# Stage changes with one meeting of the engines, ScalarE clearing semaphores, and TensorE and VectorE in place of GpSimd in the middle attention stages

**Trace summary.** One profiled execution on the slowest core, in us unless ns is written; L12 is line 12 of the kernel. 1 busy time (PEld: TensorE's weight loads), 2 busy tenths in 40 slices (PEclk: granted clock), 3 DMA queues, 4 the chain that ended last, 5 costly groups with the idle time before them and its releaser, 6 DMA issues. The chain is left out here.

```text
span 6595.6 us, 91710 instructions
## 1 busy us (share of the span) xinstructions
PE 3932.2 (60%) x18682; PEld 2794.3 (42%) x18682; DVE 4832.1 (73%) x15281; ACT 3410.6 (52%) x8351; POOL 3986.8 (60%) x3584
## 2 busy tenths in 40 slices
PE   5877788888849976665443444266795610350076
PEld 2344566666636654443232222266794510340021
DVE  7788588999968766665756566488547777887797
ACT  0122377777768875554646344376542256126565
POOL 4774488888747767776777777300374057347556
PEclk9999999999969886665555555688897555555566
DMA  6100123232335554444566666699894555345453
GB/s 223 44 0 0 36 95 97 95 98 94 96 117 202 191 168 124 120 121 131 159 152 155 162 185 181 204 333 336 295 336 151 183 188 185 107 139 193 149 154 119
DMA packets 434809, 1008.72 MB, mean 153 GB/s; under 512 B 107516, under 2 KB 112639, under 8 KB 434620
## 3 DMA queue, kind: packets, MB, share of 16 engines
q1 hardware_dynamic: 322100, 853.19, 37.2%
q0 software_dynamic: 107712, 151.92, 10.4%
q10 hardware_dynamic: 4808, 1.72, 0.1%
HBM read 519.97 MB, written 493.43 MB: 154 GB/s over the span
## 5 line engine op out<-in xcount | busy, mean ns | idle before, releaser
L541 POOL DMA_INDIRECT xrow<-T,gidx x588 | 614.4, 1045 | 710.0 <-POOLq L564 508.8
L541 POOL DMA_INDIRECT r_X<-E,gidxb x392 | 427.9, 1092 | 151.0 <-issue 109.5
L1734 PE MATMUL r_psO<-bias_L_gnn_b_l,ones 1*128 1x512 f32 x200 | 203.4, 1117 | 434.6 <-ACT r_z L1772 434.6
L992 PE MATMUL psX<-mask,X 128*128 128x512 f32 x784 | 385.8, 615 | 96.3 <-DVE mask L1125 57.8
L1438 PE MATMUL r_psO<-bias_L_gnn_b_l,ones 1*128 1x512 f32 x400 | 275.4, 774 | 186.3 <-ACT r_xT L1467 186.3
L1005 PEld LDWEIGHTS psM<-wrel,eT 128*128 128x128 f32 x3136 | 366.4, 192 | 25.6 <-issue 25.6
L1005 PE MATMUL psM<-wrel,eT 128*128 128x128 f32 x3136 | 374.4, 275 | 0.0
L2251 PE MATMUL r_w_psX<-ownal,mside 128*128 128x4 f32 (+1 forms) x12 | 3.0, 352 | 580.0 <-PEq L564 580.0
L1056 ACT COPY eT<-psX 128x1024 f32<-128x1024 f32 x196 | 197.6, 1008 | 282.9 <-PE psM L1005 167.8
L1812 DVE SCALAR_TENSOR_TENSOR r_acc<-r_acc,sameb,r_X 128x128 f32<-128x128 f32 x588 | 207.3, 353 | 173.1 <-ACT r_X L1750 119.7
L1442 PE MATMUL r_psO<-wsage,r_xT 128*128 128x128 f32 x1600 | 331.1, 327 | 0.0
(11 more groups left out here) (441 smaller groups left out, 14406.3 us busy)
## 6 DMA issues: line engine op xcount, KB each, us to landing
T<-r_lin_out SPq DMA_DIRECT2D x100, 544.0 KB
AS<-r_acc SPq DMA_DIRECT2D x147, 256.0 KB, 2.9
T<-n_tout SPq DMA_DIRECT2D x50, 544.0 KB, 3.6
r_lin_nodes<-T SPq DMA_DIRECT2D x50, 544.0 KB
r_s_own<-T SPq DMA_DIRECT2D x100, 272.0 KB, 2.8
T<-r_s_tout SPq DMA_DIRECT2D x100, 272.0 KB, 2.1
r_fin_nodes<-T SPq DMA_DIRECT2D x50, 544.0 KB, 3.8
GS<-r_s_acc SPq DMA_DIRECT2D x98, 264.0 KB, 2.1
```

What stands on the lines that cost most here:

```text
L541: pool.indirect_dma_start(out=dst, out_offset=None, in_=table, in_offset=bass.IndirectOffsetOnAxis(ap=index, axis=0), bounds_check=last, o ...
L992: m = t.matmul(psX[:, half * 512:(half + 1) * 512], X[:, s.par * TS + k, :], mask[:, k % 2, half * 512:(half + 1) * 512], start=True, stop ...
L1734: t.matmul(psO[i % 2][q][:, :, :], ones[0:1, :], biases["L1_gnn_b_l1"][0:1, :, :], start=True, stop=False)
```

**Timings so far.**

- time, median of 3: 6607.96 us (6604.67 to 6611.7)
- the profiled execution's own time: 6597.53 us
- its span: 6595.6 us
- mean granted TensorE clock: 0.741 of full
- TensorE matmul busy: 3932.2 us (60%)
- VectorE busy: 4832.1 us (73%)
- ScalarE busy: 3410.6 us (52%)
- GpSimd busy: 3986.8 us (60%)

**Computes.**

```python
edge_index = jnp.stack([src, dst])          # N = 50000 nodes, D = 128, E = 25000 edges, all float32
x = _layernorm(x + _L0_gnn_ref(x, edge_index, edge_type_8, ...))   # relational layer: 8 edge types
x = _layernorm(x + _L1_gnn_ref(x, edge_index, ...))                # two mean-aggregation layers
x = _layernorm(x + _L2_gnn_ref(x, src, dst, edge_weight))          # three weighted propagations
x = _layernorm(x + _L3_gnn_ref(x, edge_index, ...))                # three attention convolutions

def _gat_conv(x, src, dst, W, a_src, a_dst, b, concat):   # src, dst with self-loops
    h = (x @ W).reshape(N, H, C)                          # 4 heads of 32; the last convolution 1 of 128
    e = jax.nn.leaky_relu(al_s[src] + al_d[dst], NEG_SLOPE)
    p = jnp.exp(e - segment_max(e, dst)[dst])
    z = segment_sum(p, dst)
    alpha = p / (z[dst] + 1e-16)
    out = segment_sum(h[src] * alpha[:, :, None], dst)
    return (out.reshape(N, H * C) if concat else out.mean(axis=1)) + b
```

**Change tried.** At the end of a stage the two further meetings go, and ScalarE clears the semaphores, ahead of its own work in the next stage; the next stage takes other semaphore numbers, and a set is handed out again only one stage later.

In the relational stage the residual sum goes from GpSimd to VectorE. The transposes have one PSUM buffer in place of two, and the freed bank holds copies of gamma and beta, which VectorE then reads from PSUM. The orders of all five engines are changed. Later stages also read gamma and beta from a copy in PSUM.

In the middle attention stages VectorE does the weighing of the gathered rows. The sum with the node's own part is no longer formed on VectorE: two scaled parts (`mean` and `z`) go to TensorE, which adds them in PSUM by two matmuls with the identity for each tile in place of one transpose. In the second of these stages the bias, which GpSimd added, comes by one more matmul per tile.

```diff
@@ -558,13 +558,16 @@
 
         def closing(sems, c):
 
-            nc.all_engine_barrier()
             for x in sems:
-                nc.sync.sem_clear(x)
-            nc.all_engine_barrier()
+                nc.scalar.sem_clear(x)
+            held.pop(0).close()
+            held.append(ctx.enter_context(ExitStack()))
+
+        held = [ctx.enter_context(ExitStack()) for _ in range(2)]
 
         def names(prefix, c, *keys):
-            out_ = [c.enter_context(nc.semaphore(prefix + k)) for k in keys]
+            home = ctx if c is ctx else held[-1]
+            out_ = [home.enter_context(nc.semaphore(prefix + k)) for k in keys]
             return out_
 
...
@@ -880,8 +883,10 @@
             mask = sb("mask0", [P, 2, R * P], fp32, c)
             psX = pb("psX", [P, R * P], c)
             psM = [pb(f"psM{i}", [P, 512], c) for i in range(2)]
-            psT = [pb(f"psT{i}", [P, TS * P], c) for i in range(2)]
+            psT = pb("psT", [P, TS * P], c)
             psO = [pb(f"psO{i}", [P, TS * P], c) for i in range(2)]
+            psR = pb("psR0", [P, 2, D], c)
+            gammarow, betarow = psR[:, 0, :], psR[:, 1, :]
             loaded = names("r0_", c, "own_loaded0", "own_loaded1")
             stored = names("r0_", c, "stored0", "stored1")
             kept = names("r0_", c, "sums_kept0", "sums_kept1")
...
@@ -926,7 +931,7 @@
                         sp.dma_start(node_rows(X1, s.n), res[s.par][:, TS:U, :]).then_inc(stored[s.par], 16)
                         sp.dma_start(slot_rows(X1, s.n), res[s.par][:, 0:TS, :]).then_inc(stored[s.par], 16)
 
-                    pipelined(sp, [(load, 1), (keep, 1), (store, -3)], ends=3)
+                    pipelined(sp, [(load, 2), (store, -2), (keep, 2)], ends=3)
                     for i in range(2):
                         sp.wait_ge(stored[i], 32 * (STEPS // 2))
 
...
-
-                    def residual(s):
-
-                        for k in range(TS):
-                            slot_rows_moved(pool, s, k)
-                        nodes_loaded(pool, s)
-                        wait(pool, s_added, free(s, 1))
-                        nc.gpsimd.tensor_tensor(rest[s.par][:, :, :], own[s.par][:, :, :], spread(rows["L0_gnn_beta"], U), ALU.add).then_inc(s_rest, 1)
...
@@ -973,7 +970,7 @@
                                 pool.wait_ge(kept[i], 16 * len(range(i, STEPS - 1, 2)))
                             gather(pool, cap[:, :], AS, leadslot[:, 0:1], s_lead, last_slot)
 
-                    unrolled(pool, [(residual, -1), (fetch_own, 1), (lead_sums, 1), (place_records, 2), (fetch, 3)], ends=3)
+                    unrolled(pool, [(place_records, -1), (fetch, 3), (fetch_own, 1), (lead_sums, 1)], ends=3)
                     for i in range(2):
...
@@ -1017,14 +1014,14 @@
 
                     def transposes(s, q):
                         g = GROUPS[q]
-                        wait(pe, s_ev, s.n * 3 + q - 1)
+                        wait(pe, s_ev, s.n * 3 + q)
                         if g == 0:
                             for k in range(TS):
                                 slot_rows_moved(pe, s, k)
                         elif g == 1:
                             nodes_loaded(pe, s)
                         for j in range(TS):
-                            m = t.transpose(psT[(s.par + q) % 2][:, j * P:(j + 1) * P], own[s.par][:, g * TS + j, :], ident[:, :])
+                            m = t.transpose(psT[:, j * P:(j + 1) * P], own[s.par][:, g * TS + j, :], ident[:, :])
                         m.then_inc(s_tr, 1)
 
...
-                    pipelined(pe, [(products(1), 0), (edges(0), 2), (messages(2), 1), (products(2), 0), (edges(1), 2), (turns(1), 1), (messages(3), 1),
-                                   (messages(0), 2), (edges(2), 2), (products(0), 1), (turns(2), 1), (messages(1), 2), (edges(3), 2), (turns(0), 2)], ends=3)
+                    pipelined(pe, [(messages(2), 1), (edges(0), 2), (turns(0), 1), (products(2), 0), (products(0), 1), (messages(3), 1), (turns(1), 1), (edges(1), 2),
+                                   (messages(0), 2), (edges(2), 2), (turns(2), 1), (messages(1), 2), (products(1), 1), (edges(3), 2)], ends=3)
 
                 @block.scalar
...
-                            sc.copy(xT[:, q, :], psT[(s.par + q) % 2][:, :]).then_inc(s_ev, 1)
+                            sc.copy(xT[:, q, :], psT[:, :]).then_inc(s_ev, 1)
                         return part
 
                     def relu(q):
...
-                    pipelined(act, [(first_norm(1), -1), (evacuate_edge(2), 2), (evacuate(1), 1), (second_std, -2), (relu(2), 0), (evacuate_edge(3), 2),
-                                    (evacuate(2), 1), (relu(0), 1), (second_norm(0), -2), (relu(1), 1), (evacuate_edge(0), 3), (second_norm(1), -2), (first_std, 0),
-                                    (evacuate_edge(1), 3), (evacuate(0), 2), (first_norm(0), 0)], ends=3)
+                    pipelined(act, [(first_norm(0), -1), (relu(2), 0), (evacuate(2), 1), (evacuate_edge(2), 2), (first_norm(1), -1), (second_std, -2), (first_std, 0),
+                                    (evacuate_edge(3), 2), (second_norm(0), -2), (evacuate(0), 2), (evacuate_edge(0), 3), (second_norm(1), -2), (evacuate(1), 2),
+                                    (relu(0), 1), (evacuate_edge(1), 3), (relu(1), 1)], ends=3)
 
                 @block.vector
...
+                    v.tensor_copy(gammarow, rows["L0_gnn_gamma"][:, :]).then_inc(s_set, 1)
+                    v.tensor_copy(betarow, rows["L0_gnn_beta"][:, :]).then_inc(s_set, 1)
                     v.tensor_copy(rec[:, :, 4], gidx[:, 0:EPP]).then_inc(s_rows, 1)
-                    dve.wait_ge(s_set, 1)
+                    dve.wait_ge(s_set, 3)
                     dve.wait_ge(s_iota, 1)
                     ch1, ch1b, ch2, ch2b = Chain(dve, s_ch1, U + 4), Chain(dve, s_ch1b, 1), Chain(dve, s_ch2, U + 4), Chain(dve, s_ch2b, 1)
 
...
+                    def residual(s):
+
+                        for k in range(TS):
+                            slot_rows_moved(dve, s, k)
+                        nodes_loaded(dve, s)
+                        wait(dve, s_added, free(s, 1))
+                        v.tensor_tensor(rest[s.par][:, :, :], own[s.par][:, :, :], spread(betarow, U), ALU.add).then_inc(s_rest, 1)
+
                     def scale(s):
                         zs = z[s.par][:, :, :]
                         dve.wait_ge(s_app1, s.n + 1)
-                        v.tensor_tensor(zs, zs, spread(rows["L0_gnn_gamma"], U), ALU.mult).then_inc(s_scaled, 1)
+                        v.tensor_tensor(zs, zs, spread(gammarow, U), ALU.mult).then_inc(s_scaled, 1)
 
                     def add_rest(s):
                         zs = z[s.par][:, :, :]
...
-                    pipelined(dve, [(masks(2), 2), (scan(3), 1), (second_stats, -2), (masks(3), 2), (add_bias(0), 1), (scan(0), 2), (masks(0), 3),
-                                    (factors(ch2b, 1, s_std2, s_norm2, s_res), -2), (scale, -1), (scan(1), 2), (add_bias(1), 1), (add_rest, -1), (masks(1), 3),
-                                    (first_stats, 0), (add_bias(2), 1), (scan(2), 2), (factors(ch1b, 0, s_std1, s_norm1, s_app1), 0), (add_messages, 1)], ends=3)
+                    pipelined(dve, [(masks(2), 2), (second_stats, -2), (masks(3), 2), (scan(0), 2), (first_stats, 0), (masks(0), 3),
+                                    (factors(ch2b, 1, s_std2, s_norm2, s_res), -2), (add_bias(0), 1), (scan(1), 2), (factors(ch1b, 0, s_std1, s_norm1, s_app1), 0),
+                                    (add_bias(1), 1), (masks(1), 3), (scale, -1), (scan(2), 2), (add_bias(2), 1), (add_rest, -1), (add_messages, 1), (residual, 1),
+                                    (scan(3), 2)], ends=3)
             edges_gathered()
             slots_moved()
...
                 psO = [[pb(pre + f"psO{i}_{q}", [P, TS, D], c) for q in range(NQ)] for i in range(2)]
+                psR = pb(pre + "psR", [P, 2, D], c) if k_ else None
+                gammarow, betarow = (psR[:, 0, :], psR[:, 1, :]) if k_ else (rows["L1_gnn_gamma0"], rows["L1_gnn_beta0"])
...
+                        if k_:
+                            v.tensor_copy(gammarow, rows["L1_gnn_gamma1"][:, :]).then_inc(s_set, 1)
+                            v.tensor_copy(betarow, rows["L1_gnn_beta1"][:, :]).then_inc(s_set, 1)
+                            dve.wait_ge(s_set, 3)
                         ch1, ch1b, ch2, ch2b = Chain(dve, s_ch1, NT + 4 if k_ else 4), Chain(dve, s_ch1b, 1), Chain(dve, s_ch2, NT + 6), Chain(dve, s_ch2b, 1)
 
...
-                            ch2.mark(v.tensor_tensor(z[s.par][:, :, :], z[s.par][:, :, :], spread(rows[f"L1_gnn_gamma{k_}"], NT), ALU.mult))
+                            ch2.mark(v.tensor_tensor(z[s.par][:, :, :], z[s.par][:, :, :], spread(gammarow, NT), ALU.mult))
 
                         def shift(s):
                             zs = z[s.par][:, :, :]
                             dve.wait_ge(s_ch2, ch2.base + 1)
```

(123 more changed lines are left out.)

**Forecast.** VectorE, busy 90%, bounded the relational stage, TensorE next; TensorE's chain and VectorE were weighed in middle attention, clears and meetings at stage ends. 6608 - 20 - 50 - 8 + 10 = 6540 us, range 6475 to 6635 us; faster 0.74.

**Outcome.** Slower: a run takes 1.7% more time than it did.

The changed kernel takes 6726.66 us (median of 4 runs, 6724.06 to 6728.4) against 6609.83 us for the kernel before, run beside it. The ratio is 1.0174, with a 95% interval of 1.0156 to 1.0192: it is slower by 117 us. The forecast was 6540 us.

A forecast was written before the change was run, and what follows sets the result against it.

The forecast's parts named there:

- Middle attention, net 10 us worse: Both middle attention stages: 5.3 us a step expected, losing 40 us in the quiet part, winning about 30 where GpSimd hindered VectorE.
- Its strongest other side: Middle attention at half clock, 6.7 to 7.7 us a step, relational stage gaining little: near 6670 us; slower overall given 0.20.
- The clock would rise with a busier TensorE: Middle attention: from 0.55 granted clock, a mixture of half and full was expected, since busy TensorE had 0.97 in the relational stage.
- Relational stage, 50 us off: Relational stage: moving the residual sum from GpSimd to VectorE brings a step from 21.6 to 20.6 us, saving 50 us.
- The stall: Relational stage: GpSimd's 3.45 us sum stretches a 12-column VectorE instruction to 4.17 us, costing VectorE up to 4 us a step.
- Stage ends, 20 us: All stage ends: 11 us of semaphore clears and 8 us of 38 meetings leave every engine's path; 20 us taken off.
- Gamma and beta in PSUM, 8 us: Stages reading gamma and beta: copies in PSUM spare GpSimd's gathers some stalls, 8 us off.

**Why the prediction was wrong.**

The prediction said 6540 us and faster; measured were 6727 us against 6610. All of the loss, and more, is in the second middle attention stage. Scores and sums of the second convolution went from 345.6 to 551.0 us, while all other stages together won 78 us. The main cause is that the change adds the bias there by one-row matmuls that take turns with full ones. With the bias back on GpSimd the kernel took 6466.8 us (0.978 of before); with the bias matmuls gathered ahead of the products (on one row as before, two of twice the columns in place of four), it took 6457.8 us; with all 128 rows in each, in the same places, 6483.4 us. The forecast of 6540 us was itself 57 to 82 us above these three.

Point by point:

- **Middle attention, net 10 us worse.** This is the step that failed. The prediction priced eight identity matmuls in place of four transposes, took one number for both stages (5.3 us a step) and left the four bias matmuls that the second stage adds out of the sum. Its strongest other side went up to 7.7 us a step, in both stages, and did not name them either. The second stage took 10.3 us a step. Its eight matmuls for products and bias took 6.0 us, where four products in a row took 2.18 us before, and nearly everything ran at half clock. The eight identity matmuls, priced at 4.1 us at half clock, took 3.4.
- **The clock would rise with a busier TensorE.** The prediction argued from the relational stage, where a busy TensorE had a clock of 0.97, and expected a mixture of half and full clock in both attention stages. Each stage was nearly all of one kind. In the changed kernel the first middle stage has TensorE busy 71% and the clock at 0.97; the second has it busy 92% and the clock at 0.52. Putting the same bias matmuls into the first stage took it from 242 to 511 us and from 0.97 to 0.52. In one piece of the second stage the fall can be watched. The lines give start and duration; a float32 matmul leaves two records, so x2 is one matmul (PE) or its weight load (PEld):

```profile
5583.62 0.30 PEld L2645 LDWEIGHTS r_s_psG<-wgat,r_s_xT 128*128 128x128 f32 x2
5583.62 0.50 PE L2645 MATMUL r_s_psG<-wgat,r_s_xT 128*128 128x136 f32 x2
5584.05 0.51 PE L2644 MATMUL r_s_psG<-b2row,ones 1*128 1x136 f32 x2
5584.49 0.82 PE L2645 MATMUL r_s_psG<-wgat,r_s_xT 128*128 128x136 f32 x2
...
5585.25 0.82 PE L2644 MATMUL r_s_psG<-b2row,ones 1*128 1x136 f32 x2
```

  The identity matmuls before them had run at full clock; in the middle of the alternation a matmul goes from 0.50 to 0.82 us, with no wait before it. Why it falls there no run shows.
- **The cost of the alternation.** In these lines, even at full clock, one-row and full matmuls by turns start 0.43 us apart, and the weight load starts together with its own matmul. With all 128 rows in the bias matmuls they started 0.23 us apart, and each load 0.11 us ahead of its matmul. The Trainium skill, "TensorE: Matmul & The Clock Gate", section "Step-by-step: what each phase is for", says that TensorE pulls a weight load ahead of running matmuls when the row groups don't conflict or it goes to the background weight buffer. The trace agrees in so far as the loads run ahead among full matmuls and not where the rows change from 1 to 128 and back; no run isolates which of the two conditions fails there. At half clock the distance is 0.75 us. An estimate from these rows: at full clock a step of the second stage would take about 6.2 us (eight times 0.43, eight identity matmuls at 0.22, and 1.0 of waiting for ScalarE), against 10.3 measured and 4.8 in the first stage. So about 4 us of the loss of 5.5 us a step go with the clock, and the rest with the distance.
- **The two stages without the bias matmuls.** Here too the term was wrong, in its sign: the forecast was 10 us slower for both together. The first stage won 22.5 us with its scores; its clock went to full, and its step became 4.8 us (242 us over 50) in place of 5.3 before. The second, with the bias back on GpSimd, took 280.6 us with its scores in place of 345.6, at full clock and with VectorE busy without a gap. Together that is 87 us faster in place of 10 slower, and more than makes up the distance between the forecast and the kernel without the alternation. In the second stage before (busy times of PE, PEld, DVE, ACT and POOL after the window and its length, then the clock) VectorE shared the work with GpSimd, and 36 steps took 210 us:

```profile
5720.00:5930.00 210.00, 110.42 (x434) 90.82 (x434) 179.58 (x355) 46.73 (x72) 92.12 (x70) 0.53 0.42 141
```

  No run tells apart what GpSimd's leaving and what the clock is worth here.
- **Relational stage, 50 us off.** Right in direction, 32 us measured; the other runs, with the same code in this stage, had it 24 to 29 us shorter than before. The stall was read rightly: the instruction that was held up while GpSimd formed its sum (between the bars: busy us and mean ns in the window; first before, then after) is now short. VectorE's busy time fell from 19.4 to 18.1 us a step (960.8 us in 1070 before, 883.1 us in 1040 after), with the sum on it at 1.75 us.

```profile
L1170 DVE SCALAR_TENSOR_TENSOR var<-ln 128x12 f32<-128x12 f32 x97 | 126.9, 1308 | 3.3
```

```profile
L1169 DVE SCALAR_TENSOR_TENSOR var<-ln 128x12 f32<-128x12 f32 x97 | 16.6, 171 | 3.3
```

  The Trainium skill, "SBUF — State Buffer", section "Who interferes with whom", says that a VectorE instruction with two SBUF inputs contends with a GpSimd instruction that reads SBUF, and calls this an exclusive lock. The trace agrees: 1308 ns on average with GpSimd's sum there, 171 ns without. What was mis-sized is what remains: a step went from 21.6 to 21.3 us, not to 20.6. That is 15 us over 50 steps; the rest of the gain lies at the stage's start and end. TensorE has work for 18.2 us of each step and waits in its fixed order, most for the following two (us in total, times, longest); that these waits set the step is likely, but no run changed the order alone.

```profile
PEld psT L1024 <- issue: 177.9, 139, 3.9
...
PE psT L1024 <- DMA own<-in_x_dram,ownidx: 117.2, 45, 3.1
```

- **Stage ends, 20 us.** Right in direction and too small. The prediction read the 378 clear records as 189 clears of two records, 30 ns each, 11 us in all. But each semaphore has one record (36 for the 36 semaphores of the relational stage), they follow each other at 0.06 to 0.07 us, and together they took 25 us. With the old stage ends put back alone the kernel took 6771.7 us in place of 6726.7. Of the 56 us between the two profiled executions 30 lie in one stage that ran at a lower clock, and 26 remain. The next stage's first instruction came 3.3 us after the relational stage's meeting with the old stage ends and 0.15 us after it with the new ones, and 33 us sooner summed over all stage ends. So 26 to 33 us, an estimate.
- **Gamma and beta in PSUM, 8 us.** Under-sized if anything: the three propagations won 20.6 us, of which some 7 us belong to stage ends, and the mean issue of the gathers in two of them fell from 1092 to 1049 ns. No run took this part alone.

**What to carry to other kernels.**

In this kernel a bias matmul on one row was cheap only when it did not take turns with full matmuls. Put bias rows in front of the products, where TensorE waits anyway, or give them all 128 rows. And price every instruction that a diff adds to the engine that will be the limit, stage by stage: two stages that share their code but for one line differed by a factor of two here.

**What the runs showed of the hardware that was not expected.**

- TensorE's granted clock does not follow the busy share of the profile. It was 0.52 at 92% (one-row and full matmuls by turns), 1.00 at 82% (full matmuls in their place), 0.97 at 92% (one-row matmuls gathered). The Trainium skill, "TensorE: Matmul & The Clock Gate", section "What's actually happening", says that the gate is set by how busy TensorE has been recently. Measured by the profile's busy share that does not hold in the first of these. But there each matmul is put down with 0.82 us while they start 0.75 us apart, so the share of 92% hides any pause between them; the runs don't say what share of that time the engine was at work.
- Before the change the first middle stage had TensorE busy 69% and the clock at 0.55, with transposes; after it 71% and 0.97, with identity matmuls. The Trainium skill, "TensorE: Matmul & The Clock Gate", section "Part 4: PE-mode transpose", says that transpose mode does not count as busy in the same way. The trace fits that, but no run changed the transposes alone.
- In the first aggregation, whose code the old stage ends do not touch, the clock was 0.86 in the profiled execution with the old stage ends and 0.90 in that of the changed kernel; the stage took 587 us in the one and 557 us in the other.
- Two forms of the same four bias matmuls a step, by turns with the products, differ by far more than the matmuls themselves: against 280.6 us without them the second stage with its scores took 301.9 us with all 128 rows in each and 551.0 us with one.
